# New order, bank, eviction and zero-matmul tables for a four-layer attention kernel on eight cores

## The edit

Only tables differ. The four engines' orders, the banks of the pieces and the zero-matmuls are new throughout. `EX_ON_V` holds bit masks: the turned blocks that VectorE reads out of the banks number 25 in place of 32 (13 in place of 9 in CROSS0, 1 in place of 9 in WINDOW, 7 in place of 9 in SELF2, 2 in place of 3 in CROSS2, 1 and 1 as before in TOPK16 and CROSS3). `WINDOW_ON_V` gives VectorE 7 of the 8 window projections in place of 2. `FILL_DIGITS` sums to 512 units of 128 columns in place of 286. `LOAD_LATER` has 12 entries in place of 10, all small.

```diff
--- before.py
+++ after.py
@@ -297,8 +297,8 @@
 NO_BANK = ("ln", "lnx", "cn", "cnx", "stack", "m", "tkend", "keep", "kb", "out", "ex", "pv", "save")
 
 
-EX_ON_V = [[0, 0, 0, 0], [2, 11, 10, 14], [10, 14, 10, 10], [0, 8, 0, 0], [7100], [7], [1]]
-WINDOW_ON_V = {'q': [0, 0, 0, 0], 'k': [1, 0, 0, 1]}
+EX_ON_V = [[0, 0, 0, 0], [15, 15, 3, 11], [2, 0, 0, 0], [0, 4, 0, 0], [25651], [3], [1]]
+WINDOW_ON_V = {'q': [1, 0, 1, 1], 'k': [1, 1, 1, 1]}
 def reader(x):
 
     if x[0] in ("hT", "q") and x[1][0] > SELF2:
@@ -392,37 +392,37 @@
 FILL_STEP = 128
 
 TAKEN = [
-    ("qeerrrggggrqggeerrreeggqeerrqrrgeggrrrqmmeeeqeeeqoofqmmeemmmqooeoggmmmggfmmmmfmmggmmmfmmmhhmfgmo"
-     "fohaofaoofaooohhhooooooahhoafooiiiihhhoomfcmmcfmffnncmppffnnnmnnhhcnffcnnnppkkfhhppppkkanhnnhann"
-     "nnnahnnnppopnnooaopppoopppcpppcppbcppbabdcacdbdbajjjjcaannaiidcnndiinmmmmnllllmmcbppcappabpapkkd"
-     "bkadodakiiboodcodboodciicmdbcddcmllcbdkkkpmbbplmlmmbpopjkppndjjjdodannandnndaobllloboobccalcbbjj"
-     "jpcajccppanpppnndancdnndabaaabacbdcacdcbdbbdaabadcdddbbbbdadcbbiiiiimimmmiiiiimmmmmiiimiimmmmmmm"
+    ("rrggeggrrreeeerrggggqrrreeehqqqgeeeeerrrrqmmeeeeqqqqeggmmmggmmmmmggmggmmfmmmmmmffmmmfogmffmffoao"
+     "oooaoaofooffoffoooooffoffahhooaoooiiiihhoomcmnnmmcnnhfnhhnnnnncnnnnhnnhhhmncnhhnnnnhhmppphpcnnkk"
+     "kkphaboopppabooabppooppppppacppppppbccabppcacdjjjjacadandiiiinnnmdnncdmmamllllmmccapkappapkkkppa"
+     "obadidboiidcooodobcdibcdcbmmdbddcdllcllkkppbppbbkkppmmdbjjdjdommjdndallannanlnnolbooooabbcpcbacb"
+     "jajjpcpppccjapnndcdnndnncbacccbdabdaadbaabbcaabcdbabbbdadddbbddiiiiiimmimmiiimmmmmmmmiiiiiimmmmm"
      "mmmaaaaaiiiimmmmmmmmaaaaaaaaaaaiiiimmmmmmmmaaa"),
-    ("eeqggggqgegeegegeegeqqqgqgqeeeeeqfeeeeqqggggffggfghhffahffaahhhfhhhiiiihhfcmfffccffhhfffkkhhkahh"
-     "hakaooccbcbbdaaddjjccajnjnaiiiinmmllllbpappaakkdbbkddkioociddcicbcdbilildkklplkjpkdjbjjddannnkaa"
-     "blbbclccljjljljjacdaanccaddbcaaabbaaadccbdcdcbdbabddddbbbbadcbiiiiiimmiiiiimmmiiimiimmmaaaaaaiii"
-     "immmaaaaaaaaaaiiiimaa"),
-    ("rrrrrrrrrrrergrrmmqoommmmoeommmmmmmmmmgmooaoooooooaoafoohiioiicmmmnnppnnncnmcnnppfkkppknnannnhnn"
-     "nkpponopapoppppcppbpacdbcbajjajjdcidiiinmmnlllmlpcacbpkkdaoakkbodidobimdcdimcicbllpmkbbmlklpkjpo"
-     "nmkdjjjdandoooboclalbbljcjacljppppjpnnndnabcddbbdcbdaabiiiimmiiiiiiimiiimmiimmmmaiiiimmmaaaaaiii"
-     "immmmma"),
-    ("qqqqqqaaccabaacqcbdaadccbdabddicdbaiccbiikdkkbdkabalcldjlbjljjcacdbdbdbaaaaa"),
+    ("ggggeeeeegggggeeqqeehqqqeqeeeqeeeeeqqqgggggggggffffffffafaaffffffffhhiifiihhcmmmmhhhhcchhhhhhhhh"
+     "kkkakbooaabbcccaadjjccjjaaddiininnnimallllccakppaakpkkbdiddcibbciddcciddbbdllillkkbkdjbjjddkjkal"
+     "laablbbclclcjjajcjjdaccandacdbccbbccaaaaaabdbbcbddabdbbbddddabdiiiiimmiiiiimmiiiiimimmaaaaaaiiii"
+     "mmaaaaaaaaaaiiiimaa"),
+    ("rrrrrrrrrrgerrrrmmqemmmmmmmmmmmmmmgmooooaoofooooooaoaoooiioiinnncfnnnnnnhnnncnnnnmpcppnpkhkkkapb"
+     "oopppoppppapppcbpacpbcajjdjjiiidindcmmmlmlllapkkpaaokdkbiooodoidcbbmdicimcllllpbkpppbpmmkkdjjojm"
+     "ddkjannnnlnlooobolapbclbajpjccppjpjdnnnncabddbbbadabdciiiiimmiiiiimmmmmiiiimiimmmaiiiimmmmaaaaai"
+     "iiimmmmma"),
+    ("qqqqqqqaadccabaabbcccaccdadadibdiddccbbbaiikkdkkdlaalbllcbjjcjjcadbbdbdaaaaa"),
 ]
 BANK_DIGITS = [
-    "012345012345123045124305140253142051240315203542103524103521035413054120345120345210342510342510",
-    "432514023541025341025413205414312410254032154301254310253014230514251340254120514204521043520145",
-    "230145230142531024510234541501425032512453104235105402140312054320134201530531450341521541254021",
-    "302154153414530152013205401340213024135025025042014230310154215134250134205134210415234534015342",
-    "54125421541203542103542054123054130245132013240513240513240513240513240513240513",
+    "012345012345012351024351403251402514031254301250413250431254031523410534215031452310452310423150",
+    "241352014350215403251420340521340534251043254105234015243051234015324013524320154153421052310254",
+    "310254301254103251402323513245301204125432510342541025304253104304132451503150312502150210140123",
+    "452013403514035032515053201304154215234053403415031402351305401352450241352043152435021430214354",
+    "35421542142314532014532405241305421305421302154302154302154302154302154302154302",
 ]
 FILL_DIGITS = [
-    "000000000000000000000000000000000000000100000000000000000000000000000000000000000000000000000000",
-    "000000000000010001000000001000000000000000000001000000000000000000000000000000000000000000000000",
-    "00010130004060000000000000000000000000000000000000000000000000000000000010006040000a000100200000",
-    "00000000100030000010000010000000100570000i600000000000000000000012000000201000040000000020100070",
-    "0100000a0000000000000000000000000000000086l65000f020086l60000m66000f020085",
+    "000000000001020000002000200000300000100000003042000000000310000100000000000000000000000000000200",
+    "000000000000000000000100000000009220000000000000000000000001000000000000000000004000000002000000",
+    "000000020a1300003000102000010000000000000000000000000000000000000302000220281675213022200000000e",
+    "000026000000000120000038308100000402000200596i302a8148e62341425e602e1004000100204401000400000322",
+    "0215600000061g00000000000000000000000000000000962980022010078r700017070036100204",
 ]
-LOAD_LATER = [0, 7, 123, 32, 32, 95, 140, 114, 144, 29]
+LOAD_LATER = [0, 0, 0, 2, 1, 0, 1, 2, 0, 0, 4, 0]
 
 PE_ORDER, DVE_ORDER, ACT_ORDER, POOL_ORDER = [order_of(engine, turns) for engine, turns in zip("TVSP", TAKEN)]
 SP_ORDER = [x for x in ACT_ORDER if x[0] == "mT"] + [("out", (CROSS3, 0))]
```

## What the kernel has to compute

```python
# layer 0: modulated full self-attention, cross-attention to the context, GELU MLP
x = x + gate_a * (softmax(q @ k.T * scale) @ v @ W_proj + b_proj)          # 512 keys
x = x + (softmax(q_c @ k_c.T * scale) @ v_c @ W_cproj + b_cproj)           # 77 keys
x = x + gate_m * (gelu(mod(ln(x)) @ W_mlp1 + b_mlp1) @ W_mlp2 + b_mlp2)
# layer 1: attention in shifted windows of 64, top-16 cross-attention, SwiGLU MLP
x = x + g_msa * (window_attention(mod(ln(x))) @ w_so + b_so)
top_s, top_i = jax.lax.top_k(q @ k.T / sqrt(8), 16)                        # of 77 keys
x = x + g_mca * (softmax(top_s) @ v[top_i] @ w_co + b_co)
x = x + g_mlp * (silu(a) * b @ w_m2 + b_m2)                                # a, b = halves of h @ w_m1 + b_m1
# layer 2: masked self-attention with rotary embedding, masked cross-attention, GELU MLP
x = x + g_msa * (attention(rope(q), rope(k), v, attn_mask) @ attn_out_W)   # 512 keys
x = x + g_x * (attention(q_c, k_c, v_c, cond_kv_mask) @ co_W)              # 77 keys
x = x + g_mlp * (gelu(mod(ln(x)) @ mlp_W1 + mlp_b1) @ mlp_W2 + mlp_b2)
# layer 3: cross-attention of the modulated rows to the modulated context
x = x + (softmax(q @ k.T / sqrt(8)) @ v @ Wp + bp)
```

## Where the time went without the edit

| | before |
|---|---|
| time, median of 3 runs | 283.43 us |
| lowest and highest run | 279.8 and 283.6 us |
| profiled execution, span of the slowest core (core 4) | 281.6 us |
| spans of the 8 cores | 276.0 to 281.6 us |
| TensorE matmul busy | 253.3 us (90%) |
| VectorE busy | 215.2 us (76%) |
| ScalarE busy | 190.4 us (68%) |
| GpSimd busy | 90.3 us (32%) |
| mean granted TensorE clock, core 4 | 0.956 |

### One profiled run, no edit

How to read it: one execution, slowest core, us unless ns; L and a number is a source line. 1 busy time by engine, 2 the same in 40 slices (tenths; PEclk the granted TensorE clock), 3 DMA queues, 4 the chain that set the end, 5 groups by cost and what they waited for, 6 DMA issues and landing times.

```text
span 281.6 us, 8366 instructions; the slowest of 8 cores (276.0 to 281.6 us)
## 1 busy us (share of the span) xinstructions
PE 253.3 (90%) x3036; PEld 176.8 (63%) x3049; DVE 215.2 (76%) x871; ACT 190.4 (68%) x533; POOL 90.3 (32%) x144
## 2 busy tenths in 40 slices
PE   5969999999989999999989999677999999878875
PEld 2535666556657778877767786356789757634532
DVE  5379999999863457589999968999999999345361
ACT  4525477789999979889699745568562587505542
POOL 4300046120308472033883516837651000000110
PEclk9779999999999999999999759968999999999999
DMA  6889500000000000000000000000000000000000
GB/s 141 244 260 335 218 2 4 3 2 4 2 3 9 0 2 2 3 2 3 0 0 5 5 0 3 0 2 2 0 3 0 2 0 2 3 0 3 1 0 12
DMA packets 3073, 9.07 MB, mean 32 GB/s; under 512 B 779, under 2 KB 2008, under 8 KB 2648
## 3 DMA queue, kind: packets, MB, share of 16 engines
q1 hardware_dynamic: 2528, 8.34, 9.8%
q10 hardware_dynamic: 504, 0.18, 0.2%
HBM read 8.41 MB, written 0.07 MB: 30 GB/s over the span
## 4 chain that ended last, share of the span: by engine, by line
PE 55%; DVE 25%; ACT 9%; issue 5%; DMA 3%; POOL 2%; SPq 0%; DVEq 0%; ACTq 0%; POOLq 0%
PE bank L1405 15%; PE outputs L1717 6%; PE bank L1458 4%; DVE left L1345 4%; PE bank L1527 3%; PE bank L1658 3%; DVE top L1339 2%; DVE left L1132 2%; DVE top L1351 2%; ACT PQ L1048 2%; PE outputs L1733 2%; DMA ada_then_heads<-in_ada 2%; PE bank L1601 2%; PE bank L1621 2%; PE bank L1568 2%
## 5 line engine op out<-in xcount | busy, mean ns | idle before, releaser
L842 POOL TENSOR_TENSOR rstd<-veps,half_neg 128x1 f32<-128x1 f32 x27 | 15.2, 561 | 117.4 <-DVE veps L1118 117.4
L1315 DVE TENSOR_REDUCE mmax<-bank 128x1 f32<-128x512 f32 x64 | 40.4, 683 | 4.2 <-PE bank L1527 3.9
L943 ACT ACTIVATE PT<-bank 128x512 f32<-128x512 f32 x64 | 35.0, 602 | 5.0 <-PE bank L1658 4.3
L1048 ACT ACTIVATE PQ_others<-bank,shift 128x77 f32<-128x77 f32 (+1 forms) x144 | 33.2, 344 | 7.4 <-DVE shift L1348 5.8
L1048 ACT ACTIVATE PQ<-bank,shift 128x77 f32<-128x77 f32 (+2 forms) x80 | 25.5, 437 | 13.3 <-DVE shift L1324 11.0
L1324 DVE TENSOR_REDUCE shift<-bank 128x4 f32<-128x308 f32 (+2 forms) x56 | 26.7, 516 | 7.3 <-PE bank L1568 4.0
L945 ACT ACTIVATE PT<-bank 77x512 f32<-77x512 f32 (+2 forms) x40 | 22.5, 603 | 4.7 <-PE bank L1405 3.9
L1206 DVE COPY PT<-bank 77x512 f32<-77x512 f32 (+2 forms) x32 | 21.2, 681 | 5.3 <-PE bank L1405 5.3
L1405 PE MATMUL bank<-ident,PQ_others 128*77 128x128 f32 (+1 forms) x144 | 22.8, 297 | 1.6 <-ACT PQ_others L1048 1.4
L1421 PE MATMUL bank<-spread_out 128*128 128x512 bf16 (+3 forms) x89 | 22.1, 319 | 0.8 <-issue 0.3
L858 POOL TENSOR_SCALAR left<-left 128x308 f32<-128x308 f32 x16 | 15.7, 982 | 19.7 <-DVE left L1132 18.7
(11 more groups left out here) (169 smaller groups left out, 581.0 us busy)
## 6 DMA issues: line engine op xcount, KB each, us to landing
W<-in_w SPq DMA_DIRECT2D x1, 1920.0 KB, 25.9
ada_then_heads<-in_ada SPq DMA_DIRECT2D x1, 1664.0 KB, 10.4
Wg<-in_raw SPq DMA_DIRECT2D x1, 1088.0 KB, 20.1
rows<-in_row SPq DMA_DIRECT2D x1, 896.0 KB, 17.2
context_then_hidden<-in_wc SPq DMA_DIRECT2D x1, 512.0 KB, 14.2
rope<-in_rope SPq DMA_DIRECT2D x1, 512.0 KB, 20.3
vrows<-in_vrow SPq DMA_DIRECT2D x1, 448.0 KB, 12.9
W<-in_w SPq DMA_DIRECT2D x1, 384.0 KB, 20.4
```

The costliest lines, as they stand in the source:

```text
L943: act.activation(to, frm, ACT.Exp, scale=SCALE).then_inc(ready_by_scalar.sem, 1)
L1048: ins = act.activation(unturned(b, n)[:, k], src[:, k], ACT.Exp, bias=shift[:, b, n % slots, i:i + 1], scale=1.0 if s == TOPK16 else -1.0)
L1315: dve.tensor_reduce(mmax[:, b, t, h:h + 1], src[:, :], AX, ALU.max).then_inc(empty, 1)
```

## Measured

Slower: a run takes 3.6% more time than it did.

| | before | after |
|---|---|---|
| time, median | 282.36 us (4 runs, 279.8 to 283.6) | 293.1 us (4 runs, 291.34 to 296.14) |
| ratio after to before | | 1.0364, 95% interval 1.029 to 1.0437 |
| profiled execution, span of the slowest core | 281.6 us | 291.1 us |
| median span of the 8 cores there | 277.65 us | 286.0 us |
| matmul busy, span less matmul busy (slowest core) | 253.3, 28.3 us | 270.3, 20.8 us |

The account below looks back on a forecast made before the run. TensorE was taken to set the pace over most of the span, except from the top-16 stage to layer 2; 283.4 - 3 (clock) - 4 (idle time) + 3 (paid zeros) = 279.4, predicted as 279.5 us, range 272.5 to 288.

Parts of the forecast that it names:

- Denser zeros win back 3 us of clock around the top-16 stage: Top-16 stage to layer 2: up to 5 us to be had at full clock from 158 to 172 us, 3 expected back.
- A new order wins 4 us of idle time: Top-16 stage to layer 2: spreading the four streams' top-16 work over TensorE-bound stretches could take 4 us of idle time.
- Up to 20 us of zeros are added, and about 3 us of them paid: TensorE: 28,900 more columns of zeros at 0.70 ns add up to 20 us; outside waits about 3 us is paid.
- Bank reads are a wash: Seven copies fewer take 4.8 us from VectorE, add 4.2 to ScalarE; five more window projections return to VectorE: nearly even.
- The strongest way to the other side: Waits fall elsewhere, half the added zeros precede ready work, no clock returns: 289.4 us; slower by over 2% had chance 0.18.

## Afterwards

### Why the prediction was wrong

**The main cause.** The change costs 10.7 us, and two things of like size make up most of it. The first is the table of zero-matmuls from layer 2 on, thinner than before (135 units of 128 columns for 178). It lets TensorE's clock fall in the last 30 us, from layer 2's cross-attention to the end, where the granted clock of the slowest core is 0.80 for 0.98, and the stretch takes 34.3 us for 30. The kernel before with that part alone took 284.65 us for 280.49 (ratio 1.0155, 95% interval 1.0075 to 1.0235). The kernel after with the old zeros put back there took 288.42 us, against 293.1 with the new. The second is the new orders, banks, bank reads and table loads together: with equal zeros in both, the new tables took 285.95 us and the old 282.35. Which of these tables costs it, no run shows. The 377 units of zeros ahead of layer 2 can't be told from nothing in the new order (ratio 1.0339 without them, 1.0364 with them).

The medians, each less the kernel before in its batch of runs, line up so:

| step | above before |
|---|---|
| old tables, the 108 units ahead of layer 2 taken out | +1.7 us |
| new orders, banks, reads, loads in | +5.3 us |
| the thinner zeros from layer 2 on in | +8.7 us |
| the 377 new units ahead of layer 2 in (the whole change) | +10.7 us |

The steps are differences of medians. The second is clear of its uncertainty (ratios 1.0057 and 1.0209, with intervals apart), and the third is by the run of that part alone (1.0155 on the old tables); the last is not.

**Step by step.** The forecast was 279.5 us with a range of 272.5 to 288, from a sum of three terms.

- *Denser zeros win back 3 us of clock around the top-16 stage.* The 3 us were priced on the 14 us from 158 to 172 us, where the slowest core had a clock of 0.64 with TensorE busy throughout. There nothing came back: the slowest core of the kernel after reads 0.64 in the same window, with TensorE busy 13.87 of 14 us, and three of the eight cores have a dip between 150 and 172 us, where two had one before. The mechanism worked behind it. From 172 to 195 us the clock rose to 1.00, from 0.94 and 0.69 on the slowest core, but VectorE was busy 14.31 of the first 15 us and paced it, and the forecast had rightly priced that clock low. By the medians of the cores the passage from the last window score to layer 2 shrank from 62.3 to 61.3 us, and with the 377 units taken out it took 62.5. The zeros are worth 1 us there, not 3.
- *The term that was missing: the zeros were taken as one sum.* I added the digits up to +226 units and asked only what the increase would cost and save. I never asked where the table became thinner. It did so in the last two attentions, where TensorE waits in turn for VectorE and ScalarE, and where the old zeros carried the clock. Ahead of the norm of each of these attentions and of its first turned blocks stood 73 units in all, and now 17. The sum had no term for this; it measured 3.4 to 4.5 us in the three pairs of kernels that differ by it alone.
- *A new order wins 4 us of idle time.* This term failed by most: it was put at 4 us won, and the new tables cost 3.6. TensorE's idle time did shrink, from 28.3 to 20.8 us on the slowest cores, but zeros filled it. Orders, banks, bank reads and table loads cost 3.6 us, by the two kernels with equal zeros: by the medians of their cores 2.3 us between the first and the last score product for layer 0's maxima, 1.5 us on the way from there to layer 1's window scores, and 0.9 us ahead of both. In the first, every core had the clock at or near 0.5 for some us between 30 and 40 us, in every kernel with the new orders; what in them does it stays open. In the second, the chain goes through ScalarE, which is a reading of the traces and was not tested. The chain by line, before (78.1 to 103.5 us, core 6) and then after (80.1 to 107.0 us, core 4):

```profile
by line: PE bank L1405 24.5%; PE outputs L1717 20.6%; PE bank L1658 10.0%; PE bank L1621 8.8%; PE bank L1507 7.3%; PE bank L1601 3.7%; PE bank L1608 3.6%; PE outputs L1733 3.4%; POOL xhat L847 3.2%; PE bank L1568 2.9%; issue 2.7%; POOL rstd
```

```profile
by line: PE bank L1405 13.8%; ACT PT L943 13.6%; PE outputs L1717 10.0%; ACT L927 8.3%; ACT context_then_hidden L1061 7.6%; issue 6.3%; PE bank L1658 6.2%; PE outputs L1733 3.7%; PE bank L1621 3.6%; PE bank L1507 3.6%; ACT OG L958 3.5%; PE 
```

  Two table loads (L927) lie in this stretch in both kernels. Only in after are they in the chain, with the exponentials (L943) beside them, and ScalarE is busy 25.28 of 26.9 us for 22.76 of 25.4.
- *Up to 20 us of zeros are added, and about 3 us of them paid.* The added time was nearer 25 us (29.0 as recorded, with ten zero-matmuls missing from the trace of before), since a column took 0.78 ns in the kernel after for the 0.70 reckoned with. What is paid could not be measured: the 377 units ahead of layer 2 show with 1 to 2 us in the medians, which their intervals don't tell from zero. In an order that they were not placed for the same zeros are dear: the old orders took 296.38 us with all the new zeros (ratio 1.0445), and 284.65 us, in another batch and with a ratio of 1.0155, with those from layer 2 on alone.
- *Bank reads are a wash.* As totals of the engines they are: VectorE 215.7 for 215.2 us, ScalarE 192.7 for 190.4. As events they are not. Put into the old orders alone they cost 9.6 us (ratio 1.0279), with one wait of 2.6 us for a window projection, so a sum of durations said nothing on them.
- *The strongest way to the other side* was named with 289.4 us, which lies outside the stated range, and the direction came out so. Its mechanism did not: it had half of the added zeros standing ahead of ready work. The loss came from zeros that were taken away, and from the order.

What the traces show of the clock agrees with the Trainium skill, "TensorE: Matmul & The Clock Gate", section "What's actually happening": TensorE's gate has two states, and activity is what opens it. In slices of 2.5 us every core here reads 1.0 or 0.5, with values between only in slices that a dip fills in part, and with more zeros the clock from 172 to 195 us is 1.00 on all eight cores. The page adds that the monitor's window runs freely against the program. The cores fit that without proving it: in the kernel before they have between three and five dips each, on one program, and only the ones near 185 and 280 us are common to all. For a forecast of the slowest of eight cores this matters, since the slowest core of the profiled executions lies 4.0 us (before) and 5.1 us (after) above the median core.

The Trainium skill, "Trainium Kernel Development and Optimization", section "Performance Expectations", calls matmul busy time a bad measure of how near a kernel is to its roofline, and names the busy share of weight loads as a good one beside another. The trace agrees with the first half: TensorE's matmul share rose from 90 to 93% while the kernel slowed. It doesn't bear out the second: the share of weight loads stayed at 63% while the time grew by 3.6%, since the zero-matmuls bring weight loads of their own (18.2 us of them in the kernel after).

### What to carry to other kernels

Compare a table of filler work stage by stage, and look first for the stages where it gets thinner: here 43 units of 128 columns fewer cost 4 us, and 377 put in elsewhere moved nothing that could be measured. Filler belongs to the order that it was made for: put into the old order, all the new zeros took the ratio to the kernel before to 1.0445. A new order, a new set of readers and new fillers should be timed apart, because the totals (TensorE's idle time 7.5 us less, VectorE's and ScalarE's busy time nearly unchanged) pointed the other way from the clock and the chain.

### What the runs showed of the hardware that was not expected

- The price of the lower clock depends on the shape of the matmul. On the slowest core of the kernel after, the median score product of 32 rows by 308 columns in float32 took 419 ns ahead of 272 us, at 1.00, and 796 ns behind 274 us, near 0.5; a turn of 128 columns went from 273 to 418 ns, and the longest matmuls of zeros (512 columns) from 379 to 634 ns. That is 1.9, 1.5 and 1.7 times.
- The clock fell with TensorE far from idle: it had been busy 3.46 and 3.63 of the 6 us ahead of the fall (the kernel after, and the kernel before with the new zeros from layer 2 on), and it stayed up in the same place with 4.71 of 6. Nor does the recorded busy time alone tell when it falls: in the kernel after with the old zeros from layer 2 on and two blocks of one-column matmuls moved, it fell soon after 30 us, behind 5 us in which TensorE was busy for 4.73.
- The 377 units ahead of layer 2 kept TensorE busy for 38.3 us in the profile of the kernel after. Taking them out changed the medians (each less the kernel before in its batch) by 2.1 us, and by 0.9 us where both kernels had the old zeros from layer 2 on.
